# Node update of a graph network: router logits from the raw rows, normalised afterwards for all tiles; the division shared by two engines; idle matmuls on TensorE

**Trace summary.** One profiled execution on the slowest core, in us unless ns is written; L12 is line 12 of the kernel. 1 busy time (PEld: TensorE's weight loads), 2 busy tenths in 40 slices (PEclk: granted clock), 3 DMA queues, 4 the chain that ended last, 5 costly groups with the idle time before them and its releaser, 6 DMA issues. The chain is left out here.

```text
span 1754.5 us, 40495 instructions
## 1 busy us (share of the span) xinstructions
PE 1475.3 (84%) x8584; PEld 1199.5 (68%) x8585; DVE 1288.4 (73%) x3475; ACT 531.8 (30%) x2033; POOL 959.5 (55%) x1087
## 2 busy tenths in 40 slices
PE   2999949888898888888888878988886994799996
PEld 2888837667676677767667667766676994566664
DVE  5756658888787788878878778788767998455553
ACT  0231112222222222222223223333228992122221
POOL 0300037777777777777777777777740003444442
PEclk9999978999999899989999999999895555899998
DMA  5443348777888888888888888888859987433331
GB/s 165 149 133 133 133 148 246 239 236 241 242 244 247 243 249 243 245 248 250 254 256 255 247 254 254 269 254 261 253 160 287 288 276 259 147 123 119 122 117 41
DMA packets 136684, 374.15 MB, mean 213 GB/s; under 512 B 23344, under 2 KB 27442, under 8 KB 136204
## 3 DMA queue, kind: packets, MB, share of 16 engines
q0 software_dynamic: 75968, 250.03, 47.9%
q1 hardware_dynamic: 53036, 95.10, 16.4%
q10 hardware_dynamic: 7488, 27.27, 4.5%
HBM read 320.29 MB, written 54.70 MB: 214 GB/s over the span
## 5 line engine op out<-in xcount | busy, mean ns | idle before, releaser
L567 POOL DMA_INDIRECT msg_rows<-node_table,msg_index x832 | 796.6, 957 | 237.8 <-issue 222.9
L838 PE MATMUL msg_ps_sum<-msg_message,msg_hot 128*128 128x260 f32 x3328 | 835.7, 405 | 35.1 <-DVE msg_message L626 29.5
L838 PEld LDWEIGHTS msg_ps_sum<-msg_message,msg_hot 128*128 128x128 f32 x3328 | 645.4, 200 | 140.9 <-issue 40.1
L626 DVE TENSOR_TENSOR msg_message<-msg_rows,msg_ps_chain 128x2048 f32<-128x2048 f32 x208 | 473.1, 2274 | 0.2 <-issue 0.2
L740 ACT COPY msg_stage<-logit 128x48 bf16 x832 | 190.6, 231 | 169.6 <-issue 101.6
L823 PEld LDWEIGHTS msg_ps_chain<-msg_stage,msg_hotT 128*128 128x128 bf16 x2496 | 86.6, 96 | 172.5 <-issue 144.7
L823 PE MATMUL msg_ps_chain<-msg_stage,msg_hotT 128*128 128x16 bf16 x2496 | 93.5, 170 | 120.5 <-ACT msg_stage L740 106.0
L608 DVE TENSOR_SCALAR msg_hot<-lane,step_dst 128x128 f32<-128x128 f32 x832 | 186.5, 294 | 0.0
L438 PE MATMUL prp_ps_v<-proj,prp_xT 128*128 128x264 f32 x784 | 183.9, 388 | 0.0
L746 ACT ACTIVATE msg_ps_chain<-msg_z 128x32 f32<-128x32 f32 x208 | 41.8, 201 | 464.2 <-DVE msg_z L620 338.6
L438 PEld LDWEIGHTS prp_ps_v<-proj,prp_xT 128*128 128x128 f32 x784 | 146.4, 192 | 22.8
(11 more groups left out here) (187 smaller groups left out, 1312.3 us busy)
## 6 DMA issues: line engine op xcount, KB each, us to landing
msg_dst_wide<-dst_rows ACTq DMA_DIRECT2D x52, 512.0 KB
msg_rows<-node_table,msg_index POOLq DMA_INDIRECT x832
node_table<-prp_row SPq DMA_DIRECT2D x49, 260.0 KB, 2.0
sums<-msg_out SPq DMA_DIRECT2D x49, 260.0 KB
upd_agg<-sums SPq DMA_DIRECT2D x49, 260.0 KB, 3.6
x_rows<-upd_row SPq DMA_DIRECT2D x49, 257.0 KB, 3.7
prp_xt<-in_x SPq DMA_DIRECT2D x48, 256.0 KB, 2.7
upd_xt<-in_x SPq DMA_DIRECT2D x48, 256.0 KB, 4.4
```

Of the source, the lines that this page charges most:

```text
L567: pool.indirect_dma_start(out=rows[:, r, j], out_offset=None, in_=table, in_offset=bass.IndirectOffsetOnAxis(ap=index[:, r, j:j + 1], axis ...
L626: dve.tensor_tensor(message[:, b, :, 0:D].rearrange("p g (h f) -> p g h f", h=H), rows[:, q, :, 0:D].rearrange("p g (h f) -> p g h f", h=H ...
L838: ins = pe.matmul(ps_sum[:, half * BANK:][:, bass.ds(at, SUM // 2)], hot[:, q, j], message[:, q % 2, j, half * (SUM // 2):(half + 1) * (SU ...
```

**Starting point.**

| what | value |
|---|---|
| time, median of 3 (range) | 1759.82 us (1759.77 to 1760.47) |
| the profiled execution, its span | 1756.76 us, 1754.5 us |
| busy share of the span: PE, DVE, ACT, POOL | 84%, 73%, 30%, 55% |
| node update: first division, last read of the logits | 1322.18 us, 1463.65 us |
| division of one tile on ScalarE (8 instructions) | 2.02 us |
| transposes and routing matmuls of one tile on TensorE | 1.12 us and 1.72 us |
| data of one tile in the node update: two loads, one store | 260.0 KB + 256.0 KB, 257.0 KB |

**Computes.**

```python
def reference(x, src, dst, ...):
    # in the graph layer: e = leaky_relu(el[src] + er[dst]); exp_e = exp(e - e_max[dst])
    denom = segment_sum(exp_e, dst)
    a = exp_e / maximum(denom[dst], 1e-16)
    rst = segment_sum(feat_v[src] * a, dst)          # 6250 x 512, 8 heads of 64
    x = x + rst                                      # x1
    xf = (x - mean(x)) / sqrt(var(x) + 1e-5)         # layer norm of x1
    router_logits = xf @ Wr + br                     # 6250 x 8
    expert = argmax(router_logits)                   # top 1, its softmax gate is 1
    return x + relu(xf @ W1[expert] + b1[expert]) @ W2[expert] + b2[expert]
```

**Change tried.** In the node update:

- GpSimd multiplies four of the eight heads by the reciprocal denominators in one instruction per tile, ScalarE the other four. The denominators are made for two tiles at once, and the rings of divided rows become four deep.
- TensorE transposes `x1` itself, so the logits are made from unnormalised rows. Mean and variance of all tiles are kept in SBUF (GpSimd copies them), and the logits are corrected at the end, `(x1 @ Wr - mean * column sums of Wr) / deviation + br`, in two batches: tiles 0 to 39 after tile 44, and the last nine at the end. The column sums come from four matmuls with ones.
- The per-tile square root, the reciprocal and the normalised tile are gone.
- TensorE runs 28 bf16 matmuls of zeros (512 columns each, result unused) at the start of the phase, and two for each tile.
- The first two tiles are loaded ahead of `Wr` and `br`, and loads are issued six tiles ahead.

The stored row now holds the variance in place of the reciprocal deviation, so in the expert phase ScalarE takes a square root and VectorE a reciprocal for each of the 56 tiles.

```diff
@@ -914,36 +914,42 @@
 def node_update_phase(nc, c, x, sums, x1_rows, Wr, br):
 
     R = 8
+    A = 4
+    ON_ACT = 4
+    EARLY = NT // R * R - R
+    WARM, FILL = 28, 2
     with ExitStack() as ctx:
         sb, ps, sem = tensors(nc, ctx, "upd")
         wr = sb("wr", [P, KC, NX])
         brb = sb("brb", [P, NX])
+        columns = sb("columns", [P, NX])
         agg = sb("agg", [P, R, SUM])
         xt = sb("xt", [P, R, D])
-        den = sb("den", [P, 2, H])
-        rst = sb("rst", [P, 2, D])
+        den = sb("den", [P, R, H])
+        rst = sb("rst", [P, A, D])
         stats = sb("stats", [P, 2, 6])
-        std = sb("std", [P, 2, 1])
-        row = sb("row", [P, 4, XROW])
-        xn = sb("xn", [P, 2, D])
+        row = sb("row", [P, A, XROW])
         xT = sb("xT", [P, 2, D])
+        moved_mean = sb("moved_mean", [P, NT, 2])
+        rstd = sb("rstd", [P, NT])
+        shift = sb("shift", [P, NT, NX])
         ps_t = [ps(f"t{i}", [P, D]) for i in range(2)]
         ps_r = [ps(f"r{i}", [P, NX]) for i in range(2)]
+        ps_columns = ps("columns", [P, NX])
...
         @block.sync
         def _(sp):
-            sp.dma_start(wr[:, :, :], Wr.rearrange("(k p) n -> p k n", p=P)).then_inc(weights_in, 16)
-            sp.dma_start(brb[:, :], br.rearrange("(o n) -> o n", o=1).broadcast_to([P, NX])).then_inc(weights_in, 16)
-
...
             def store(i, r):
-                sp.wait_ge(xn_ready, i + 1)
+                sp.wait_ge(moments, i + 1)
                 sp.dma_start(x1_rows[bass.ds(i * P, P), :], row[:, r]).then_inc(row_out[r], 16)
 
             def step(i, r, k):
-                if exists(i + 5):
-                    load(i + 5, (r + 5) % R)
+                if exists(i + 6):
+                    load(i + 6, (r + 6) % R)
                 if not isinstance(i, int) or i > 0:
-                    store(i - 1, (r + 3) % 4)
-
-            for i in range(5):
+                    store(i - 1, (r + 3) % A)
+
+            for i in range(2):
                 load(i, i)
+            sp.dma_start(wr[:, :, :], Wr.rearrange("(k p) n -> p k n", p=P)).then_inc(weights_in, 16)
+            for i in range(2, 6):
+                load(i, i)
+            sp.dma_start(brb[:, :], br.rearrange("(o n) -> o n", o=1).broadcast_to([P, NX])).then_inc(weights_in, 16)
             tiles(sp, None, NT, R, step)
-            store(NT - 1, (NT - 1) % 4)
-            for r in range(4):
...
         @block.vector
         def _(dve):
             link = Chain(dve, ordered)
-            dve.wait_ge(weights_in, 32)
-
-            def denominator(i, r, k):
-
-                s = r % 2
-                dve.wait_ge(tile_in[r], 32 * (k + 1))
-                wait(dve, averaged, i - 1)
-                link(dve.tensor_scalar(den[:, s], agg[:, r, D:SUM], 1e-16, None, ALU.max))
-                dve.reciprocal(den[:, s], den[:, s]).then_inc(den_ready, 1)
+
+            def denominators(i, r, k, n):
+
+                for a in range(n):
+                    dve.wait_ge(tile_in[r + a], 32 * (k + 1))
+                wait(dve, averaged, i + n - R)
+                wait(dve, scaled, i + n - R)
+                link(dve.tensor_scalar(den[:, r:r + n], agg[:, r:r + n, D:SUM], 1e-16, None, ALU.max))
+                dve.reciprocal(den[:, r:r + n], den[:, r:r + n]).then_inc(den_ready, n)
 
             def add_mean(i, r, turn):
 
-                s = r % 2
+                s = r % A
                 dve.wait_ge(averaged, i + 1)
-                wait(dve, row_out[r % 4], 16 * turn)
-                dve.tensor_tensor(row[:, r % 4, 0:D], xt[:, r], rst[:, s], ALU.add).then_inc(added, 1)
+                dve.wait_ge(scaled, i + 1)
+                wait(dve, row_out[s], 16 * turn)
+                wait(dve, transposed, i - A + 1)
+                wait(dve, moments_kept, i - A + 1)
+                dve.tensor_tensor(row[:, s, 0:D], xt[:, r], rst[:, s], ALU.add).then_inc(added, 1)
                 dve.wait_ge(added, i + 1)
-                link(dve.bn_stats(stats[:, s], row[:, r % 4, 0:D]))
+                link(dve.bn_stats(stats[:, s % 2], row[:, s, 0:D]))
                 carry_wait(dve, c)
-                dve.bn_aggr(row[:, r % 4, D:XROW], stats[:, s]).then_inc(moments, 1)
-
-            def normalise(i, r):
-                s = r % 2
-                dve.wait_ge(std_ready, i + 1)
-                link(dve.reciprocal(row[:, r, D + 1:XROW], std[:, s]))
-                wait(dve, transposed, i - 1)
-                dve.tensor_scalar(xn[:, s], row[:, r, 0:D], row[:, r, D:D + 1], row[:, r, D + 1:XROW],
-                                  ALU.subtract, ALU.mult).then_inc(xn_ready, 1)
+                dve.bn_aggr(row[:, s, D:XROW], stats[:, s % 2]).then_inc(moments, 1)
 
             def keep_routes(i, s):
                 dve.wait_ge(routed, i + 1)
-                dve.tensor_tensor(c.route[:, bass.ds(i * NX, NX)], ps_r[s][:, :], brb[:, :], ALU.add).then_inc(routes_read, 1)
-
-            denominator(0, 0, 0)
-            denominator(1, 1, 0)
-            add_mean(0, 0, 0)
-            denominator(2, 2, 0)
-            add_mean(1, 1, 0)
-            normalise(0, 0)
+                dve.tensor_scalar(c.route[:, bass.ds(i * NX, NX)], ps_r[s][:, :], 1.0, None, ALU.mult).then_inc(routes_read, 1)
+
+            def normalise_routes(first, last, kept, turn):
+
+                n = last - first
+                routes = c.route[:, first * NX:last * NX].rearrange("p (t e) -> p t e", e=NX)
+                wide = [P, n, NX]
+                dve.wait_ge(rooted, turn)
+                dve.wait_ge(routes_read, kept)
+                dve.reciprocal(rstd[:, first:last], rstd[:, first:last])
+                link(dve.tensor_tensor(shift[:, first:last], moved_mean[:, first:last, 0].unsqueeze(2).broadcast_to(wide),
+                                       columns[:, :].unsqueeze(1).broadcast_to(wide), ALU.mult))
+                link(dve.tensor_tensor(routes, routes, shift[:, first:last], ALU.subtract))
+                link(dve.tensor_tensor(routes, routes, rstd[:, first:last].unsqueeze(2).broadcast_to(wide), ALU.mult))
+                link(dve.tensor_tensor(routes, routes, brb[:, :].unsqueeze(1).broadcast_to(wide), ALU.add))
+
+            denominators(0, 0, 0, 2)
+            denominators(2, 2, 0, 2)
 
             def step(i, r, k):
-                if exists(i + 3):
-                    denominator(i + 3, (r + 3) % R, k + (r + 3) // R)
-                if exists(i + 1):
-                    normalise(i + 1, (r + 1) % 4)
+                if r % 2 == 0 and exists(i + 4):
+                    denominators(i + 4, (r + 4) % R, k + (r + 4) // R, 2 if exists(i + 5) else 1)
+                add_mean(i, r, R // A * k + r // A)
+                if isinstance(i, int) and i == 1:
+                    dve.wait_ge(columns_summed, 1)
+                    dve.tensor_copy(columns[:, :], ps_columns[:, :])
+                if not isinstance(i, int) or i > 1:
+                    keep_routes(i - 2, r % 2)
+                if isinstance(i, int) and i == EARLY + 4:
+                    normalise_routes(0, EARLY, EARLY, 1)
+
+            tiles(dve, link, NT, R, step)
+            keep_routes(NT - 2, (NT - 2) % 2)
+            keep_routes(NT - 1, (NT - 1) % 2)
+            normalise_routes(EARLY, NT, NT, 2)
+
+        @block.gpsimd
+        def _(pool):
+            at = ON_ACT * HD
+
+            def scale(i, r):
+
+                s = r % A
+                pool.wait_ge(den_ready, i + 1)
+                wait(pool, added, i - A + 1)
+                pool.tensor_tensor(rst[:, s, at:D].rearrange("p (h f) -> p h f", f=HD), agg[:, r, at:D].rearrange("p (h f) -> p h f", f=HD),
+                                   den[:, r, ON_ACT:H].unsqueeze(2).broadcast_to([P, H - ON_ACT, HD]), ALU.mult).then_inc(scaled, 1)
+
+            def keep_moments(i, s):
+                pool.wait_ge(moments, i + 1)
+                pool.tensor_copy(moved_mean[:, bass.ds(i, 1), :], row[:, s:s + 1, D:XROW]).then_inc(moments_kept, 1)
+
+            scale(0, 0)
+            scale(1, 1)
+
+            def step(i, r, k):
                 if exists(i + 2):
-                    add_mean(i + 2, (r + 2) % R, R // 4 * k + (r + 2) // 4)
-                if not isinstance(i, int) or i > 0:
-                    keep_routes(i - 1, (r + 1) % 2)
-
-            tiles(dve, link, NT, R, step)
-            keep_routes(NT - 1, (NT - 1) % 2)
+                    scale(i + 2, (r + 2) % R)
+                keep_moments(i, r % A)
+
+            tiles(pool, None, NT, R, step)
 
         @block.scalar
         def _(act):
             def average(i, r):
 
-                s = r % 2
                 act.wait_ge(den_ready, i + 1)
-                wait(act, added, i - 1)
-                for h in range(H):
-                    ins = act.activation(rst[:, s, h * HD:(h + 1) * HD], agg[:, r, h * HD:(h + 1) * HD], ACT.Identity,
-                                         scale=den[:, s, h:h + 1])
+                wait(act, added, i - A + 1)
```

(102 more changed lines are left out.)

**Outcome.** The kernel now needs 1.6% more time.

The kernel became slower: 1788.21 us (median of 4, 1786.75 to 1790.25) against 1759.8 us, a ratio of 1.016 with a 95% interval of 1.0147 to 1.0172. The forecast was 1738 us, faster. The profiled execution has a span of 1785.8 us against 1754.5.

A forecast was written before the change was run, and what follows sets the result against it. With the clock held, DMA was to bound the node update at 2.38 us per tile: 18 us from tiles, 1 from the start, about 3 from the tail, less 0.6 in the experts, net about 22; 1738 us, range 1728 to 1754.

The forecast's parts named there:

- the clock would hold at full speed: Node update: the fills span the wait for the first tiles, so TensorE's transposes and routing take 1.4 to 1.6 us.
- The way to the slower side: Node update: clock stays at half despite fills, TensorE needs 3.5 us per tile, kernel about 1796 us; chance of slower 0.09.
- The sums of ScalarE and VectorE: Node update, work left per tile after the change: about 1.6 us on ScalarE and about 1.95 us on VectorE.
- GpSimd's division: Node update: GpSimd's division of 256 columns per tile put at 0.7 to 1.5 us, off the path.
- The DMA term: Node update: DMA bounds a tile of 791.5 kB, between 2.6 us and 2.0 to 2.3 us; 2.38 us taken.
- The 18 us that I expected from faster tiles: Node update: 48 tiles falling from 2.75 to 2.38 us each save 18 us.
- The start: Start of the node update: gains 1 us, since the first tile no longer waits behind the weights.
- The tail: Node update after the last addition, 7.4 us to the last logit: shrinks by about 3 us.
- The expert phase: Expert phase: the first tile pays 0.6 us for root and reciprocal; later ones hide behind TensorE.

**Why the prediction was wrong.**

The forecast was 1738 us; the kernel took 1788.2, against 1759.8 before the change. The main cause: TensorE ran the node update at half clock, where the two idle matmuls that each tile got take 0.85 us on the engine that every other one waits for. A tile took 3.31 us in the steady part, against 2.75 before (on the average of 48 tiles 3.18, as VectorE adds the first ones ahead of TensorE). With every idle matmul left out and the rest kept, the kernel took 1764.9 us instead of 1788.2: 23 of the 28 us lost.

The two profiled executions differ by 31.3 us. From the first addition of VectorE to the last they differ by 20.5 us (152.7 against 132.2), and this part fell to 129.0 us without idle matmuls. From the last store of the message phase to the first addition the difference is 4.5 us, in the tail 2.3, in the routing phase 0.5 and in the expert phase 2.3. The other 1.2 us lie ahead of the node update, in code that was not changed.

Step by step:

- **The step that failed was that the clock would hold at full speed, because the 28 idle matmuls span the wait for the first tiles.** They did not span it: they ended 4.35 us before TensorE's next work, and the clock was 0.50 by then. It came back for some tiles only. The granted clock was 1.00 at 1336 to 1340 us and 0.50 from 1342 us on, after TensorE, needing 1.71 us per tile at full clock, had waited 1.34 us for VectorE, which waited for a load. I had asked whether the clock would be up at the first tile, not whether it would survive the first wait. With 56 idle matmuls at the start the gap was closed, the clock was 1.00 until about 1342 us, and it was lost after a wait of 2.96 us (1789.5 us).
- **The wait for loads was not the root of it.** With three quarters of `x` no longer loaded from the ninth tile on, the clock fell after a wait of 0.75 us for VectorE, and the kernel took 1786.4 us. Two idle matmuls per tile are too few at this pace. Four gave a clock between 0.54 and 1.00 and 1770.0 us; six kept it at 1.00 through the steady part, over a wait of 0.97 us for VectorE too, and gave 1764.1 us. Two is the worst of the numbers tried: it pays for the filling and gets no clock for it. Whether the short wait or the mix of matmuls itself makes the clock fall with two was not separated.
- Before the change TensorE was busy 38.01 of 40 us at 0.50. This already showed that an engine nearly always busy with transposes and 8-column matmuls can stay at half clock. I read it as a bound, and not as a warning about the clock.
- **The way to the slower side was named with the right mechanism**, half clock and 3.5 us per tile for 1796 us; 3.31 us and 1788.2 us were measured. Its sum took 2.6 us for transposes and routing at half clock, where 2.8 stood elsewhere in the forecast; from start to start they took 2.46, and the two idle matmuls 0.85. Its chance of 0.09 was far too low: under this work no row of the kernel before showed the clock at full speed.
- **The sums of ScalarE and VectorE were nearly right, GpSimd's was too high.** ScalarE's two pieces of a tile took 1.06 and 0.59 us against 1.6 forecast for both; VectorE was busy 24.71 of 40 us, 2.05 per tile, against 1.95. GpSimd's division took 0.61 us, below my 0.7 to 1.5, which had no row behind it, and it was off the path. The Trainium skill, in "GPSIMD Engine Reference", section "Elementwise — side-by-side cycle accounting", gives 4497 ns for an addition of two inputs of 2048 f32 columns. An estimate in proportion to the columns is 0.56 us for 256, and the 0.61 us of the trace, for a multiplication, are near it.
- **The DMA term was mis-sized.** I took 2.38 us per tile, between 2.6 us from the share of 0.94 at 288 GB/s and 2.0 to 2.3 from the opening loads. Without idle matmuls VectorE waited for loads and a tile took 2.69 us at 293 to 298 GB/s; with fewer bytes and no idle matmuls it took 2.47 us and the kernel 1752.0 us. The steady share was the better guide than the rate of the opening. The 18 us that I expected from faster tiles would have been about 3, (2.75 - 2.69) x 48. With 3 in the place of 18 the forecast would have been about 1753 us. The held clock alone would not have saved it either: with six idle matmuls per tile the clock held, and the kernel took 1764.1 us, outside the stated range of 1728 to 1754.
- **The start went the other way.** I expected the first addition 1 us earlier; it came at 1329.90 in place of 1324.23 us. The phase itself began 1.2 us later (first issue at 1317.78 against 1316.54), and the message phase, whose code is the same, had already ended 1.2 us later. With the weights no longer ahead of it, the first load was issued at 1317.78 against 1317.54. The rest is VectorE's order, which puts the denominators of tiles 2 to 5 before the first addition; they waited 2.80 and 2.14 us for their loads. With them moved behind it the first addition came 4.4 us sooner. What this costs alone was not shown, as that run, otherwise without idle matmuls, lost 15 us to a later dependence (1779.9 us).
- **The tail grew instead of shrinking by 3 us.** From the last addition to the routing phase it was 9.98 us (1482.62 to 1492.60) against 7.65 (1456.45 to 1464.10), with idle matmuls at half clock between the last tiles and 1.1 us of corrections at the end. Without idle matmuls it was 8.3 us.
- **The expert phase cost more than 0.6 us.** From its first normalised tile to the end it was 256.0 us (1785.8 - 1529.8) against 253.7. The excess lies before the first result, 12.9 us after that tile against 11.2, with roots and reciprocals in the way. The clock came up later too: it was 0.50 in the first 5 us after that tile and 0.87 in the next 5, against 0.54 and 1.00 before. This is read from the traces only.

Even without idle matmuls the kernel is 5 us above the one before (1764.9 against 1760.0). The profiled executions of these two differ by 7.8 us: 1.6 lie ahead of the phase, 4.4 in its start, -3.2 between the first and the last addition, 0.6 in the tail, 0.5 in the routing phase and 3.9 in the expert phase. There the clock was still 0.50 from 5 to 10 us after the first normalised tile. Whether the roots delay it or chance does stays open.

On the clock the Trainium skill has, in "TensorE: Matmul & The Clock Gate", section "What's actually happening", that half speed is the default and activity releases it. The start of the phase agrees: with 56 idle matmuls the clock went from 0.50 at 1320 to 1322 us to 1.00 at 1324 us. The steady part does not: TensorE was busy 39.34 of 40 us and the clock stayed at 0.50. The section "HAM oscillation — how this bites in real kernels" blames waits for DMA between groups of matmuls for the fall. The order of events at 1340 us of the changed kernel is like that, with a wait of 1.34 us. The run with fewer bytes is not: with no wait for a load in the steady part, and TensorE busy 19.56 of 20 us, the clock stayed at 0.50. There the measurement decides.

**What to carry to other kernels.**

Idle matmuls that do not keep the clock cost their full length at half clock, on the path if TensorE is the bound. Work out the tile time at both levels, and read the granted clock of the steady part, not only of the start. Try none and several numbers of them: here none and six gave 1764.9 and 1764.1 us, four 1770.0, two 1788.2. And before relieving three engines, take the fourth limit, here DMA, from its steady rate: at a DMA share of 0.94 the tile without idle matmuls was only 0.06 us shorter than before (2.69 against 2.75).

**What the runs showed of the hardware that was not expected.**

- TensorE was busy 39.34 of 40 us, idle matmuls among it, at a clock of 0.50, which stayed so from 1344 us to the end of the phase at 1492. Once lost in the steady part it came back only in the kernel with four idle matmuls per tile (windows of 0.54 to 1.00); with six it was not lost there.
- DMA moved 384 to 390 GB/s in windows of 2 us at a share of 1.04 to 1.08 in the first tiles, and 293 to 298 at 0.95 to 0.97 in the steady part of the kernel without idle matmuls, with the same kinds of transfers. Why the two differ was not tried.
- VectorE's addition of 512 columns took 0.96 us instead of 0.69 where it overlapped GpSimd's division of 0.61 us, and in the kernel without idle matmuls GpSimd's took 1.02 us beside an addition of 0.69. There VectorE's denominators waited 3.5 us for such divisions from 1350 to 1440 us, against 11.0 us for loads.
